# A two-layer block kernel: two z copies on ScalarE, sums of tile 3, and the turn of C are placed elsewhere

**Profile.** The page is one execution under the profiler, slowest core; times in us unless marked ns, Lnnn a source line. Parts: engine busy times, 40 slices in busy tenths (PEclk is TensorE's granted clock), DMA queues, the critical chain, the costliest instruction groups (busy, mean ns, idle before and its releaser), DMA issues. The chain is left out here.

```text
span 581.4 us, 9764 instructions; the slowest of 8 cores (577.2 to 581.4 us)
## 1 busy us (share of the span) xinstructions
PE 510.7 (88%) x3814; PEld 327.1 (56%) x3814; DVE 402.7 (69%) x655; ACT 318.4 (55%) x465; POOL 299.6 (52%) x245
## 2 busy tenths in 40 slices
PE   2999898999989999898998969888889788888997
PEld 2945865555555777565443445444546545447746
DVE  2436667999989612546847589999998999994101
ACT  1312112443434777764656668888876788865230
POOL 1000060999999301011124179999998999941100
PEclk9999779999999999999999979999999999999999
DMA  7964575500000000000010211111111111000011
GB/s 199 269 216 126 153 238 186 152 3 3 2 3 1 6 2 2 2 1 1 1 39 0 56 37 37 54 47 46 56 41 51 37 36 37 20 0 1 0 37 36
DMA packets 22195, 32.47 MB, mean 56 GB/s; under 512 B 4515, under 2 KB 13219, under 8 KB 22147
## 3 DMA queue, kind: packets, MB, share of 16 engines
q1 hardware_dynamic: 20918, 30.73, 18.2%
q10 hardware_dynamic: 1232, 1.12, 0.6%
HBM read 24.25 MB, written 1.21 MB: 44 GB/s over the span
## 5 line engine op out<-in xcount | busy, mean ns | idle before, releaser
L1019 ACT ACTIVATE arena<-PS 128x1024 f32<-128x1024 f32 x72 | 73.6, 1024 | 68.8 <-PE PS L1737 52.1
L833 POOL TENSOR_TENSOR arena<-arena 128x1024 f32<-128x1024 f32 x44 | 103.4, 2363 | 14.9 <-DVE arena L1429 14.5
L1301 DVE TENSOR_REDUCE slots<-PS 128x1 f32<-128x512 f32 (+3 forms) x152 | 93.0, 658 | 17.4 <-PE PS L1727 15.6
L2086 PEld LDWEIGHTS PS<-ident,arena 128*128 128x128 f32 x512 | 58.3, 143 | 79.2 <-DVE arena L1529 30.6
L2086 PE MATMUL PS<-ident,arena 128*128 128x128 f32 x512 | 74.2, 280 | 27.5 <-ACT z_first L1038 17.9
L1082 ACT ACTIVATE PS<-arena,a_neg 128x512 f32<-128x512 f32 x128 | 87.7, 688 | 13.1 <-DVE arena L1529 11.5
L1529 DVE TENSOR_TENSOR_SCAN arena<-PS,carry,arena 128x512 f32<-128x512 f32 x64 | 78.6, 1267 | 5.1 <-ACT PS L1082 4.9
L1529 DVE TENSOR_TENSOR_SCAN arena<-PS,arena 128x512 f32<-128x512 f32 x64 | 73.7, 1202 | 5.9 <-ACT PS L1082 5.8
L1724 PE MATMUL PS<-arena 96*128 96x512 bf16 (+3 forms) x192 | 58.4, 341 | 5.9 <-DVE slots L1301 2.0
L1737 PE MATMUL PS<-arena 99*128 99x128 bf16 x576 | 55.4, 219 | 0.0
L833 POOL TENSOR_TENSOR arena<-arena,cos 128x1024 f32<-128x1024 f32 x20 | 47.2, 2362 | 12.4 <-DVE arena L1529 12.4
(11 more groups left out here) (243 smaller groups left out, 918.7 us busy)
## 6 DMA issues: line engine op xcount, KB each, us to landing
arena<-b_d SPq DMA_DIRECT2D x22, 256.0 KB, 3.2
arena<-arena SPq DMA_DIRECT2D x22, 192.0 KB
cos<-b_d SPq DMA_DIRECT2D x10, 256.0 KB, 3.4
arena<-arena SPq DMA_DIRECT2D x22, 64.0 KB
z_first<-in_x SPq DMA_DIRECT2D x2, 512.0 KB, 8.7
arena<-in_WqT SPq DMA_DIRECT2D x1, 1024.0 KB, 12.2
arena<-in_WkT SPq DMA_DIRECT2D x1, 1024.0 KB, 15.4
w_in<-in_WvT SPq DMA_DIRECT2D x1, 1024.0 KB, 16.0
```

The costliest lines, as they stand in the source:

```text
L833: u_ready.step(pool.tensor_tensor(u_r[u % UPAIRS], dtx[:, 2 * p:2 * p + 2, half_cols(h)], bb[q % BRING].unsqueeze(1).broadcast_to([P, 2, H ...
L1019: ins = A(pT[g % P_RING], PS[:, 2 * (g % 2):2 * (g % 2) + 2, :].rearrange("p a n -> p (a n)"), ACT.Exp, scale=SCALE)
L1301: smax_read.step(V.tensor_reduce(slots[:, h * NT + q:(h + heads - 1) * NT + q + 1:NT, a // HALF:a // HALF + 1], parts, AX_X, ALU.max))
L2086: last = tr(PS[:, TURN_BANKS[j % 2], d * P:(d + 1) * P], h_r[q % HROUNDS][:, d, j * P:(j + 1) * P], ident[:, :])
```

**Old kernel.**

| | us |
|---|---|
| time, median of 3 | 588.89 (588.75 to 589.3) |
| time of the profiled execution | 583.39 |
| its span, slowest core | 581.4 |
| scans of half 0, first to last start | 329.0 to 415.8 |
| scans of half 1, first to last start | 416.9 to 516.9 |

**Computes.**

```python
x_dbl = xs @ W_x.T
dt_r, b_sel, c_sel = jnp.split(x_dbl, [DT_RANK, DT_RANK + D_STATE], axis=-1)
dt = jax.nn.softplus(dt_r @ W_dt.T + b_dt)
def step(h, inp):
    dt_t, b_t, c_t, x_t = inp
    a_bar = jnp.exp(dt_t[:, :, None] * a_diag)
    h = a_bar * h + (dt_t * x_t)[:, :, None] * b_t[:, None, :]
    y = jnp.einsum('bds,bs->bd', h, c_t) + D * x_t
    return (h, y)
...
return y * jax.nn.silu(z) @ W_out.T
```

**Change tried.** The copies of z for half 1 are placed behind decay factors 2 to 5 and no longer 0 to 3. Tile 3 of half 0 is pooled in states 3, 7, 11, 15 only (before: every odd state) and summed otherwise. Tile 3 of half 1 is summed in all states (before: added in states 9, 11, 13, 15), so its join is gone. In half 1 C is turned behind the fourth W_dt product and no longer behind the first.

```diff
@@ way(q, j)
         if h == 0:
-            return "pooled" if j == 3 and state % 2 else "summed"
-        if j == 3 and state >= S // 2 and state % 2:
-            return "added"
+            return "pooled" if j == 3 and state % 4 == 3 else "summed"
         return "pooled" if j == 2 else "summed"
...
-    MIXED = ((0, 3), (1, 3))
+    MIXED = ((0, 3),)
@@ ScalarE, the scan
                     a_ready.step(A(whole(A_BANKS[n % 2]), dt_t[:, d, half_cols(h)], ACT.Exp, scale=a_neg[:, s:s + 1]))
-                    if q == 0:
-                        keep_z(TH + d)
+                    if 2 <= n < 2 + TH:
+                        keep_z(TH + n - 2)
@@ VectorE
-                wait(y_joined, h + 1)
+                wait(y_joined, 1)
...
-                    if q and d == 2 and (q - 1, 3) in ADDED:
-                        add_y(q - 1, 3)
...
-            add_y(ROUNDS - 1, 3)
@@ TensorE
-                    if d == 0:
+                    if d == (DTL - 1 if h else 0):
                         for i in range(TH):
                             at = (h * TH + i) * P
                             last = tr(PS[:, C_BANKS[h], i * 2 * S:(i + 1) * 2 * S], x_rows[R:XR, at:at + P],
...
             for k in range(TH, NT + 1):
-                if k == NT - 1:
-                    join(1)
                 if k < NT:
                     turn_gated(k)
```

More of the change, by code:

```diff
@@ L1973, in sum_states, with join @@
                                  stop=(s == S - 1 and (h, j) not in MIXED)))
[L1975 to L1981, removed]
+            def join():
+                wait(y_pooled, POOLED.index((S - 1, 3)) + 1)
+                y_joined.step(mm(whole(SUM_BANKS[0][3]), ident[:, :], y_s[:, 3], start=False, stop=True))
             def turned_used(q, j):
@@ L2091, in _ @@
                     if q == S and n == 3:
-                        join(0)
+                        join()
                     advance(parts, q + 1 + (n + 1) / TH)
```

**Predicted.** The prediction took VectorE to set the pace from its first scan to about 440 us. Its gains, 2.6 + 0.5 + 1 + 1.5 + 0.8 = 6.4 us, gave 582.5 us, with a range of 579.8 to 586.0 us.

**Outcome.** New time over old: 0.9942, so faster.

The changed kernel takes 0.9942 of the time of the kernel before (95% interval 0.9918 to 0.9967), measured in alternating runs on one chip: about 3.4 us less than 588.87 us. The forecast was 6.4 us less, so the direction was right and the gain about half of it.

A forecast was written before the change was run, and what follows sets the result against it.

The forecast's parts named there:

- The z copies: First scans of half 1's predecessor, half 0: copies two decay factors later let scans 1 to 4 run back to back; 2.6 us gained.
- C turned later: Ahead of the W_dt products that ScalarE waits for: frees 0.43 us of TensorE, counted as 0.5 us gained.
- The clock staying up at the start of the scan: VectorE's 2.8 us wait after TensorE's lower clock: mostly goes if the clock stays up; counted as 1 us.
- GpSimd's four fewer adds in half 0: Steady part of half 0, VectorE and GpSimd both full: GpSimd keeps up, but nothing saved by this itself.
- Tile 3 of half 1: Late in half 1: VectorE loses three adds and their waits, 3.3 us at most; counted as 1.5 us gained.
- strongest way to the other side: Rounds 24 to 31: extra scalings and sums lengthen the ScalarE-TensorE loop 1 us or more a round; 590.5 us, slower 0.05.
- Behind the scan: After the scan: one sum replaces a join of the same size, TensorE's 0.78 us gate wait goes; 0.8 us gained.

**Why the prediction was right in direction and gave twice the gain.**

The forecast was 582.5 us, 6.4 us under before; 3.4 us were measured (ratio 0.9942, 0.9918 to 0.9967), 585.5 us by this ratio, near the upper end of the forecast range of 579.8 to 586.0. The main cause of the gain is the later copies of z. With the copies alone the two first rounds of the scan went from 13.0 to 10.6 us, and the stretch from the first W_dt product of half 1 to the end took 255.7 to 255.9 us where it had taken 258.4 to 260.2; the whole time was 0.9963 of the time before (0.9920 to 1.0005). The main cause of the shortfall is the summing of tile 3 in half 1, which was forecast to win 1.5 us inside the scan and lost 1.9.

- **The z copies, forecast 2.6 us: right in sum, 2.4 us.** In the kernel before ScalarE did a copy, waiting for its product, ahead of each of decay factors 1 to 4, and VectorE waited. Two factors later, the first five scans run in 5.68 us without a gap. The two parts were off: round 0 went from 7.9 to 4.5 us, more than the 3.0 us counted, and round 1, where the last copies now stand, from 5.1 to 6.1 us, more than the tenths that were forecast.
- **C turned later, forecast 0.5 us: right, 0.56 us.** The first scan comes 6.64 us behind the first W_dt product for 7.20 before, in every run with this part, on its undisturbed cores.
- **The clock staying up at the start of the scan, forecast 1 us as a middle: right that it can, but it is a draw.** Round 2, which was 6.9 to 8.0 us before, is 5.3 us on two cores of the changed kernel, 6.8 to 7.0 on two, and 8.3 on two. On some cores the clock now stays at 1.00 there, on others it still falls; core by core that is from 2.7 us won to 1.3 us lost, 0.4 us won on average. In the run with the copies alone it was 1.0 us won on average, 5.3 us on three cores and 6.7 or 6.8 on five.
- **GpSimd's four fewer adds in half 0, forecast to save nothing by themselves: right, but "make it keep up" was not needed.** With the z copies alone rounds 5 to 15 were 5.1 us each, as with the fewer adds. Put beside the copies, the fewer adds made round 4 0.4 us longer.
- **Tile 3 of half 1, forecast to win 1.5 us in the rounds: wrong, it lost 1.9 us.** This is the step that failed. It took VectorE's adds and their waits as the gain, 3.3 us at most (three adds at 0.75 us with up to 0.53 us of waiting each come to 3.8, not 3.3), held back by GpSimd, and named the three more sums on TensorE without pricing them as a limit; TensorE looked free at 18.10 of 20 us. In rounds 26 to 30 TensorE was busy 27.90 of 31.77 us before and 29.88 of 33.69 with the change: its idle time, 3.9 and 3.8 us, stayed, and its added work came out as added time. Before, 3.7 us of that idle time were waits for a scaling of ScalarE: two banks of turned tiles go back and forth between the two engines, and a tile added by VectorE frees its bank without ScalarE. With the sums alone half 1 took 101.9 us for 100.0. With only TensorE's or only ScalarE's added work cut to a quarter in three of its four states it took 101.3 us. With the up products of the same rounds cut to a quarter, the sums cost nothing in the four rounds in which the clock was the same with and without them (23.14 us with them, 23.25 without), where they cost 1.3 us beside the full up products (26.40 and 25.08). The forecast named a longer loop between ScalarE and TensorE as its strongest way to the other side, but at 1 us or more a round, where 1.9 us in five rounds came.
- **Behind the scan, forecast 0.8 us: right in mechanism, too small.** TensorE's wait for the last gate behind the join is gone, and where the clock had stayed up the stretch from the last scan to the first down product went from 17.8 to 16.8 us. On six of eight cores before, it took 19.1 to 19.3 us, because the clock fell there; with the sums it is 16.8 us on every core. The forecast was read from core 7, one of the two without that fall. Of this larger gain only 1.0 us is sure to belong to the sums: in the changed kernel with tile 3 of half 1 put back to VectorE the clock stayed up on all six undisturbed cores, and the stretch was 17.8 us.

By the measured sizes, on core 0: 0.55 + 2.1 - 1.9 + 2.5 = 3.2 us. Of the 2.5 us behind the scan 1.5 are the clock; without them this sum would be 1.7 us, less than the 2.9 us at which the forecast range ends, so that the measured time fell inside it owes something to luck. The sums of tile 3 brought nothing that the whole time shows: with tile 3 put back the kernel took 0.9948 of the time before (0.9912 to 0.9985). In the traces that kernel was 0.9 us shorter on average from the first W_dt product to the end, as 1.9 us lost and 1.0 us won come to.

What stays open is how the 1.9 us divide between TensorE's queue and the chain through ScalarE, since the two halves that were tried (0.6 us each) don't add up to it. Open too is how often the clock falls in each kernel, as each has one trace.

**What to carry to other kernels.**

Work moved off the engine that looks like the limit goes somewhere: before counting its time as won, add it to the receiving engine in the very rounds where it lands, and subtract only idle time that isn't a hand-off between engines. Here TensorE, busy for 88% of a stretch in which it passed buffers back and forth with ScalarE, was full in practice. A copy that waits for a slow producer belongs behind as many of an in-order engine's urgent instructions as its own consumer allows; here two places were worth 2.4 us, and two lines of code.

**What the runs showed of the hardware.**

The clock of TensorE falls at two places of the scan where its work has gaps: near round 2 on all eight cores of the kernel before, and at the end of the scan on six. On core 0 of the kernel before it fell from 1.00 to 0.50, from 2.4 to 1.2 GHz, behind a stretch in which TensorE was busy 1.06 of 3 us, and again around the end of the scan, behind 1.29 of 3 us:

```profile
334.00:337.00 3.00, 1.06 (x8) 0.83 (x7) 3.00 (x4) 2.05 (x4) 2.60 (x2) 0.91 0.05 20
337.00:340.00 3.00, 1.74 (x9) 1.37 (x8) 3.00 (x4) 2.49 (x5) 2.55 (x3) 0.50 0.24 67
340.00:343.00 3.00, 3.00 (x9) 1.97 (x8) 3.00 (x4) 1.92 (x3) 3.00 (x2) 0.50 0.13 31
512.00:515.00 3.00, 1.29 (x8) 1.06 (x6) 3.00 (x3) 1.38 (x3) 1.26 (x1) 0.82 0.00 0
515.00:518.00 3.00, 3.00 (x12) 1.83 (x11) 2.31 (x4) 0.69 (x1) 0.00 (x0) 0.61 0.00 0
```

In the changed kernel TensorE is busier at the second place, where the last scan starts at 517.8 us (512.6 above), and its clock stays (core 7):

```profile
515.00:518.00 3.00, 2.97 (x16) 1.56 (x13) 3.00 (x4) 2.94 (x5) 0.49 (x1) 1.00 0.00 0
518.00:521.00 3.00, 2.08 (x12) 1.13 (x10) 2.74 (x4) 1.37 (x2) 1.72 (x1) 1.00 0.00 0
521.00:524.00 3.00, 3.00 (x14) 1.84 (x14) 0.99 (x3) 1.37 (x2) 0.18 (x1) 1.00 0.00 0
```

These falls went with 1.3 to 1.5 us more behind the scan (19.1 to 19.3 us for 17.8) and up to 3 us in round 2 (8.3 us for 5.3). That the same code keeps its clock on one core and loses it on the next makes a part of the gain of any change here a matter of chance. The Trainium skill, page "TensorE: Matmul & The Clock Gate", section "Part 1: The HAM clock gate", says that the throttled state is the default and that activity releases it, and that the moment of a change isn't tied to the kernel and so varies from run to run; the spread of round 2 over the cores of one run, 5.3 to 8.3 us, agrees.

The stretch ahead of the scan varied more than any part of the change was worth: the first W_dt product of half 1 started anywhere from 317.4 to 328.4 us on undisturbed cores. Where the clock was the same, the rounds of the scan repeated to 0.1 us, so stretches of the scan told changes apart that whole times could not.
